# Order of VectorE's residual add and context scaling in the last of six attention stages

**Profile.** The page is one execution under the profiler, slowest core; times in us unless marked ns, Lnnn a source line. Parts: engine busy times, 40 slices in busy tenths (PEclk is TensorE's granted clock), DMA queues, the critical chain, the costliest instruction groups (busy, mean ns, idle before and its releaser), DMA issues.

```text
span 1825.2 us, 44456 instructions
## 1 busy us (share of the span) xinstructions
PE 1618.6 (89%) x12684; PEld 1210.6 (66%) x12684; DVE 1015.1 (56%) x3550; ACT 892.2 (49%) x2785; POOL 670.3 (37%) x972
## 2 busy tenths in 40 slices
PE   3899989999999998788999888999999998988886
PEld 2677767777777776565666666666666665866664
DVE  1444455555555523766777545555555556467775
ACT  1344444444444432435666555555555554356664
POOL 0222212222222211654555444445455444124443
PEclk8899899999999998979999999999999999999999
DMA  7920003000000022000000143344334332000000
GB/s 183 181 54 0 0 9 119 22 8 8 8 9 8 1 105 71 1 1 23 21 23 15 56 139 99 94 118 111 105 89 126 98 110 82 1 20 20 18 13 21
DMA packets 72668, 99.97 MB, mean 55 GB/s; under 512 B 10264, under 2 KB 69502, under 8 KB 72062
## 3 DMA queue, kind: packets, MB, share of 16 engines
q1 hardware_dynamic: 72574, 98.78, 20.0%
HBM read 63.20 MB, written 35.56 MB: 54 GB/s over the span
## 4 chain that ended last, share of the span: by engine, by line
PE 66%; issue 10%; DVE 8%; ACT 8%; DMA 5%; POOL 2%; SPq 1%; DVEq 1%; ACTq 0%; POOLq 0%; PEldq 0%
PE ps_four L1707 19%; PE ps_job L1707 17%; PE ps_four L1949 5%; PE ps_turned L1957 5%; PE ps_turned L1976 5%; PE ps_out L1990 4%; DMA skew_xl<-bd_stage 3%; PE ps_out L1857 3%; PE ps_out L1707 2%; PE ps_four L1821 2%; PE ps_turned L1837 2%; ACT v L1052 2%; ACT w L984 1%; DMA skew_sa<-biased 1%; DVE biased L1524 1%
## 5 line engine op out<-in xcount | busy, mean ns | idle before, releaser
L877 POOL TENSOR_SCALAR probs<-probs,rr 112x375 f32<-112x375 f32 (+1 forms) x384 | 201.6, 525 | 646.6 <-DVE rr L1529 646.6
L1148 ACT ACTIVATE probs<-biased,mx 112x375 f32<-112x375 f32 (+1 forms) x384 | 205.6, 535 | 404.3 <-DVE mx L1524 384.9
L1225 DVE COPY probs_T<-ps_turned 125x336 f32<-125x336 f32 (+1 forms) x384 | 162.6, 423 | 140.9 <-PE ps_turned L1957 138.4
L914 POOL TENSOR_SCALAR v<-v,rr 112x375 f32<-112x375 f32 x256 | 148.9, 601 | 203.2 <-DVE rr L1398 203.2
L1524 DVE CUSTOM_DVE_ANT_0 biased<-ps_four,w 112x375 f32<-112x375 f32 x256 | 138.8, 542 | 143.1 <-PE ps_four L1949 138.4
L1052 ACT ACTIVATE v<-w,mx 112x375 f32<-112x375 f32 x256 | 154.3, 607 | 92.9 <-DVE mx L1387 92.6
L840 POOL TENSOR_TENSOR bd_stage<-bd_stage,content_mask 112x486 f32<-112x486 f32 x128 | 167.5, 1328 | 86.3 <-DVE bd_stage L1328 86.3
L1957 PE MATMUL ps_turned<-ident,probs 112*125 112x112 f32 (+1 forms) x896 | 173.1, 286 | 20.0 <-ACT att_T L984 19.0
L1957 PEld LDWEIGHTS ps_turned<-ident,probs 112*125 112x125 f32 (+1 forms) x896 | 123.6, 182 | 62.5 <-issue 30.4
L1949 PE MATMUL ps_four<-kT,qz 64*112 64x375 f32 (+1 forms) x768 | 144.8, 454 | 14.1 <-DVE mx L1524 14.1
L1976 PE MATMUL ps_turned<-probs_T,v 125*64 125x112 f32 (+1 forms) x1792 | 130.3, 273 | 0.0
(11 more groups left out here) (240 smaller groups left out, 3761.1 us busy)
## 6 DMA issues: line engine op xcount, KB each, us to landing
skew_xl<-bd_stage SPq DMA_DIRECT2D x128, 212.6 KB, 2.8
w<-skew_xl SPq DMA_DIRECT2D x128, 164.1 KB, 2.7
ctx_in<-in_ctx SPq DMA_DIRECT2D x32, 375.0 KB
skew_ca<-ff_out SPq DMA_DIRECT2D x1, 3402.0 KB, 38.6
w<-skew_ca SPq DMA_DIRECT2D x1, 2625.0 KB, 24.0
region_b<-in_L_xattn_sa_wkv SPq DMA_DIRECT2D x1, 2048.0 KB, 9.7
region_a<-in_L_xattn_ca_wkv SPq DMA_DIRECT2D x1, 2048.0 KB, 28.8
region_b<-in_L_xattn_ff_w SPq DMA_DIRECT2D x2, 1024.0 KB, 6.5
```

Of the source, the lines that this page charges most:

```text
L877: nc.gpsimd.tensor_scalar(pb[0:S, k, 0:s.NK], pb[0:S, k, 0:s.NK], rr[0:S, k:k + 1], 1.0, ALU.mult, ALU.mult).then_inc(sems["normed"], 1)
L914: nc.gpsimd.tensor_scalar(pb8[0:S, k, :], pb8[0:S, k, :], rr8[0:S, k:k + 1], 1.0, ALU.mult, ALU.mult).then_inc(sems["normed"], 1)
L1148: nc.scalar.activation(pb[0:S, k, 0:s.NK], tb[0:S, i % 2, 0:s.NK], ACT.Exp, bias=mx[0:S, k:k + 1], scale=-1.0, accum_out=rs[0:S, k:k + 1]) ...
L1225: return nc.vector.tensor_copy(out, in_)
```

**Timings so far.**

| | us |
|---|---|
| median of 3 runs | 1836.18 |
| lowest and highest run | 1827.72, 1843.66 |
| time of the profiled execution | 1826.97 |
| its span | 1825.2 |
| PE busy | 1618.6 (89%) |
| DVE (VectorE) busy | 1015.1 (56%) |
| ACT (ScalarE) busy | 892.2 (49%) |
| POOL (GpSimd) busy | 670.3 (37%) |

**Computes.**

```python
def _L3_xattn_ref(query, context, context_mask, Wq, Wk, Wv, Wo, g_q, g_c, g_out):
    q_norm = rmsnorm(query, g_q)
    c_norm = rmsnorm(context, g_c)
    Q = (q_norm @ Wq).reshape(B, Tq, H, hd).transpose(0, 2, 1, 3)
    K = (c_norm @ Wk).reshape(B, Tc, H, hd).transpose(0, 2, 1, 3)
    V = (c_norm @ Wv).reshape(B, Tc, H, hd).transpose(0, 2, 1, 3)
    scores = jnp.einsum('bhqd,bhkd->bhqk', Q, K) * scale
    scores = jnp.where(context_mask[:, None, None, :], scores, -jnp.inf)
    attn = jax.nn.softmax(scores, axis=-1)
    ...
    out = jnp.einsum('bhqk,bhkd->bhqd', attn, V)
    out = out.transpose(0, 2, 1, 3).reshape(B, Tq, dm)
    out = out @ Wo
    return rmsnorm(query + out, g_out)
```

**Patch.** In the stage `rms`, VectorE's residual add of the batch before moves from the start of slot 2 to the end of slot 1, ahead of the reciprocals of that slot. The scaling of the next batch's context and the copy of its key column move from the end of slot 1 to slot 2, behind the first two maxima. In the two other stages that use this `turn`, `final` and the scaling stay where they were; `key_column` does nothing in them.

```diff
@@ -1421,7 +1421,7 @@
                             return
                         if n == 0 and before and before[0].self_kv and not s.self_kv:
                             recip_four(*before, 3)
-                        if before and n == s.lag_v:
+                        if before and n == s.lag_v and s.name != "rms":
                             final(*before)
                         if s.self_kv:
                             add_four(s, b, n)
@@ -1430,6 +1430,9 @@
                         else:
                             for g in range(2):
                                 biased(s, b, 4 * n + g)
+                        if upcoming and n == 2 and s.name == "rms":
+                            normed(*upcoming, 1)
+                            key_column(*upcoming)
                         jobs(s, b, upcoming, n, 0)
                         for s_, b_, k in due_t:
                             turned_copy(s_, b_, 4 * k)
@@ -1451,11 +1454,12 @@
                         if upcoming and n == 0:
                             stats(*upcoming, 2)
                             stats(*upcoming, 3)
+                        if before and n == s.lag_v - 1 and s.name == "rms":
+                            final(*before)
                         if not s.self_kv:
                             recip_four(s, b, n)
-                        if upcoming and n == 1:
+                        if upcoming and n == 1 and s.name != "rms":
                             normed(*upcoming, 1)
-                            key_column(*upcoming)
                         jobs(s, b, upcoming, n, 3)
```

**Forecast.** No single engine bounds the last attention stage; PE, VectorE and ScalarE hand over heads, and once per batch all wait for VectorE. 1836.2 minus 7 x 1.2 = 8.4 us gives about 1828 us, range 1816 to 1839.

**Effect.** The edit saved 0.63% of the run time.

| us | before | after |
|---|---|---|
| median of 13 runs each, taken together | 1832.41 | 1820.58 |
| lowest and highest | 1827.64, 1843.66 | 1816.37, 1833.51 |
| profiled execution | 1826.97 | 1818.40 |
| its span | 1825.2 | 1816.6 |

The ratio is 0.9937, 95% interval 0.9916 to 0.9959: the kernel is 0.6% faster, 11.5 us (7.5 to 15.4), within 1%.

A forecast was written before the change was run, and what follows sets the result against it.

The forecast's parts named there:

- The value product 1.5 us earlier: Start of slot 2, last stage: with the add done in VectorE's idle time, TensorE's value product follows the scores, some 1.5 us earlier.
- The first exponential 1.3 us earlier: Start of slot 2: the first maximum no longer follows scaling and add, so ScalarE's first exponential comes about 1.3 us earlier.
- the reciprocal no later than 0.1 us: VectorE's reciprocal after the moved add, and with it GpSimd's scaling of probabilities, slips by 0.1 us or nothing.
- I take 1.2 us per turn as what survives: Last stage: of the time won at the start of slot 2, 1.2 us per turn survives to the next slot.
- third and fourth maxima gain 0.9 us: VectorE, slot 2: scaling now precedes the probability copy and these maxima, which gain about 0.9 us, the add plus some idle time.
- Seven turns: Last stage: seven turns have the add and seven the scaling, so the gain is 7 x 1.2 = 8.4 us.
- The slower side: VectorE held at the projection delays reciprocals, late context transposes stall PE: 0.8 us lost in seven turns, 1842 us; chance 0.03.

**Why the prediction was right, and one term of it too large.**

The main cause: in each batch of the last stage that has both, the residual add and the first maximum of slot 2 (the third of a batch's four groups of heads) were both held by 1.14 us of context scaling on VectorE, while TensorE's value product (probabilities times values) waited 1.66 us for the add and ScalarE's exponential waited for the maximum. The change puts the scaling behind both. Batches shorten from 24.42 to 23.58 us, which is 5.2 to 5.6 us in all, about half of the measured 11.5 us (7.5 to 15.4). A straight line through 141 runs of all the kernels, time against mean granted TensorE clock, gives 1.17 us per 0.001 of clock, and at equal clock the whole change is worth 6.6 us (5.7 to 7.5). About 3 us more go with a mean clock of 0.9626 in place of 0.9601; why it was higher is open.

- **Time and direction.** Forecast: 1828 us, 8.4 us less, within 1%. Measured: 1820.58 us, inside the range of 1816 to 1839. The forecast gain lies in the interval of the measured one, but that is partly luck, because two misses offset each other: batches gave less than said, and some 3 us came with the granted clock, which the sum did not have. The 1828 us were also counted from 1836.2 us, the median of three runs; 13 runs of the kernel before have 1832.41 us.
- **The value product 1.5 us earlier.** It came 1.24 us earlier, counted from the start of the slot's scores. The add was done in time, in VectorE's idle time, as forecast; what ends last now is ScalarE's probability copy, a wait of 0.42 us.
- **The first exponential 1.3 us earlier, the reciprocal no later than 0.1 us.** The exponential won 1.06 us. The reciprocal came 0.68 us after the start of the scores in both kernels.
- **"I take 1.2 us per turn as what survives", the term that was mis-sized.** It was 0.85 us. The forecast moved the scaling at its old length, 1.14 us, and let third and fourth maxima gain 0.9 us; they gained 0.5 us. In its new place the scaling runs while GpSimd scales the probabilities of four heads, and takes 1.55 us. With these GpSimd operations cut from 375 to 8 columns it took 0.87 us and the period fell by a further 0.38 us, to 23.20 us. 0.85 + 0.38 is 1.23 us, about the term as forecast. But 0.87 us is also less than the 1.14 us that the forecast moved, so 0.38 us is the most that the added collision can account for, and its exact share is not shown.
- **Seven turns.** Six gain the full 0.85 us. The last, which has only the add, gains 0.24 us. The first, which has only the scaling, gains 0.27 us against the kernel before, but loses 0.14 us against a kernel with only the key column's copy moved, whose clock drops at the same place; so little or nothing was won there.
- **The slower side.** VectorE held at the projection and late context transposes were named as a risk. The first cost nothing; TensorE's transposes of the context do wait, 0.6 us per batch, but that is less than what was won ahead of it.

The halves do not add up. From 24.42 us, the add moved alone took the period to 23.77 us, the scaling moved alone (with the key column's copy) to 23.57 us in some batches and 23.71 us in others, both to 23.58 us. Each one releases the same stretch: the add alone frees the value product, and the scaling alone frees the add and the maximum together.

The Trainium skill, in "SBUF — State Buffer", section "Who interferes with whom", says that VectorE's `tensor_scalar` in a two-port mode and a GpSimd instruction exclude each other for a whole instruction. The trace agrees in part. One scaling operation takes a median of 0.676 us beside GpSimd's 0.59 us operations, and 0.346 us where GpSimd's are narrow, which fits a scaling operation held until a GpSimd operation is through. But the recorded times are not apart: from the start of GpSimd's four operations at 1672.11 us to the end of the scaling at 1674.69 us are 2.58 us, and one after the other they would take 2.29 + 0.87, or 3.16 us. So they overlap by some 0.6 us, and nearly all of the delay is VectorE's. Whether the scaling ran in such a mode, and which port is held, no run here shows.

**What to carry to other kernels.**

An operation that nobody needs soon, standing ahead of one for which two engines wait, can cost about its length at both; move it behind, and check first what the other engines do in its new place, because it may take longer there. A wait listed against an add can be owed to what stands before the add: here moving the operation before it was worth at least as much as moving the add. When the gain is a few us in 1800, take it from the period of undisturbed batches and compare timed runs at equal clock; then ask separately whether the clock itself moved with the change.

**What the runs showed of the hardware.**

- Three VectorE scalings of 125x256 fp32 took 0.87 us beside narrow GpSimd operations, 1.14 us where one (a maximum of 0.61 us, against a median of 0.35 us) met a GpSimd operation of 0.59 us, and 1.55 us where two or more did; 0.35 + 2 x 0.6 us is 1.55 us, so one seems to get through per GpSimd operation (worked out, not shown singly). GpSimd paid little: four of its operations took 2.44 us beside the scaling in the kernels before and after, 2.32 us with the scaling moved alone, and 2.29 us in other slots.
- The mean granted clock of an execution ranged from 0.946 to 0.971, and 0.001 of it went with 1.17 us of 1830. One batch of the last stage took 25.40 us at a mean clock of 0.93 and 24.42 us at 1.00. In that batch the clock was at 0.50, the lower level (1.2 GHz), from 1727.5 to about 1730.5 us; TensorE had waited 1.66 us and then worked for 1.9 us before it fell.
